# A matrix normalized by VectorE: gate and column factors in one last step, and the diagonal added by TensorE

## The chip, the cores and the metric

The kernel runs on all 8 cores of one Trainium2 chip. Each core takes 512 of the 4096 rows and works by itself. The time is device microseconds of the slowest core; the profile is one execution, shown for that core.

## What is computed

`x` has the shape 8 x 512 x 2048, and each core has one of its 8 items. The reference, cut to what matters:

```python
w = weight[adapter_ids]                        # one of 8 matrices 2048 x 2048 per core
z = einsum('bsi,boi->bso', x, w)               # 512 x 2048 per core

z_norm = z * rsqrt(mean(z * z, axis=-1) + eps)
H_res  = sinkhorn_log((z_norm @ W_res.T).reshape(B, T, 4, 4) + H_res_base)   # 50 iterations, tau 0.1
H_pre  = softmax(z_norm @ W_pre.T + H_pre_base)
H_post = softmax(z_norm @ W_post.T + H_post_base)
g      = sigmoid(gate)
H_res  = (1 - g) * I + g * H_res
zs     = z.reshape(B, T, 4, 512)
y      = einsum('btnc,btn->btc', zs, H_pre) @ W_branch
out    = x + einsum('btij,btjc->btic', H_res, zs) + y * H_post
```

The change concerns the 4 x 4 matrix `H_res` of each row of `z` (of each token): how the last column scaling, the factor g and the (1 - g) on the diagonal are applied.

## The kernel before, in words

**The big product.** `z` is made by TensorE in 32 weight units (4 output streams, 8 units each), fetched by GpSimd's indirect DMAs, split by ScalarE (high part) and VectorE (low part, line 625) and multiplied in three products a chunk (line 909). This takes until about 204 us. Behind unit 10's low part, in pass 0, VectorE writes constants (lines 641 to 666), among them `gate[:, 1:2]` = g, `gate[:, 2:3]` = 1 - g and the masks `select`.

**The chains.** A core's 512 tokens are 4 tiles of 128. Two tiles make a group, and each group has a chain of small VectorE steps (`step`, lines 668 to 800) over 128 partitions x 32 elements (2 tiles x 16 matrix entries), which normalizes the 4 x 4 matrices in 50 iterations. `STEPS` lists them: an iteration is "row sum", "row reciprocal", "scale rows", "column sum", "column reciprocal", "scale columns" (lines 767 to 783; line 774 scales the rows out of a transposed copy `kern_t`, and its result `work` lies transposed, as t, j, i; line 783 scales the columns out of `kern`, as t, i, j). Behind the last iteration come "gated rows" (line 787: times g and the row factors, into `kern`) and "add diagonal" (line 795). `CHAIN`, the number of steps, is 313. Every step waits for the one before it by a semaphore, `chain_step[g]`. VectorE's order (lines 885 to 892): 81 steps of chain 0 by themselves (`ALONE_STEPS`), then a step of chain 0 and one of chain 1 in turn until chain 0 is done, then chain 1 by itself, then `second_blocks`.

**TensorE's order behind the big product** (lines 1148 to 1197) is written by hand. It makes `y`, then for each of 16 output planes a base (`sum_base`: `y` times H_post, plus `x`), seven of them into seven PSUM banks and six into memory by way of ScalarE. Then:

- `spread_matrix(0)` (line 1057): four products with the stationary masks `select`, 32 columns each, which bring chain 0's matrices to where the mixing needs them; it waits for the end of chain 0. In the trace a product of this kind is two passes, each with its weight load.
- ScalarE copies the result (line 516), GpSimd makes the mixing blocks of it (lines 322 to 335), while TensorE runs 18 transposes (`keep_warm`, line 1083) that only keep it busy.
- the first half's mixing (line 1064, 8 planes), with bases for more planes between (lines 1030, 1032); ScalarE copies the results out (line 522).
- a wait for the eighth of those copies, then 14 warm transposes let go by the chain's last eight steps: `WARM_STEPS` waits for `chain_step[1]` at CHAIN - 8 to CHAIN - 1, with two transposes behind each of the first six and one behind each of the last two.
- `spread_matrix(1)`, which waits for the end of chain 1; 12 more warm transposes, while VectorE makes the blocks (`second_blocks`, line 838 on); the second half's mixing (line 1078).

ScalarE and VectorE take the results out, and SyncE's queue stores them. Queues run in program order.

Of the kernel before, what the change touches and what calls it, by code (L numbers as in the profile page):

```python
# [82 lines left out]
ABSORB = ["row sum", "last row reciprocal", "scale rows", "column sum",  # L83
          "last column reciprocal", "add row logs", "add column logs",
          "new row sum", "row reciprocal", "scale rows"] + COLUMNS
MATRIX = ["gated rows", "add diagonal"]
STEPS = (START + COLUMNS + PLAIN * (FIRST_ITERATIONS - 2) + ABSORB
         + PLAIN * (SECOND_ITERATIONS - 1) + MATRIX)
CHAIN = len(STEPS)

HEADS = ["scale heads", "head max", "less head max", "head sum", "head reciprocal",
# [4 lines left out]
def build(nc, xt, xr, wt, ids, wall, base, wb, out):  # L96
    ctx = ExitStack()
    with ctx:
        def sb(name, shape, dt=F32):
            return ctx.enter_context(nc.sbuf_tensor(name, shape, dt))  # L100
# [59 lines left out]
        base_sb = sb("base_sb", [P, NLOGIT + 1])  # L160
        base_z = sb("base_z", [P, NRES])
        gate = sb("gate", [P, 3])
        square_sum = sb("square_sum", [P, TOKENS])
        ones = sb("ones", [P, 1])
        ssq = sb("ssq", [P, TILES, 2])
# [30 lines left out]
        minus_ready, masks_ready = sem("minus_ready"), sem("masks_ready")  # L196
        const_hi, const_ready = sem("const_hi"), sem("const_ready")
        gate_exp, gate_ready = sem("gate_exp"), sem("gate_ready")
        first_hi_ready = sem("first_hi_ready")
        w_hi_ready, w_lo_ready = sem("w_hi_ready"), sem("w_lo_ready")  # L200
        x_hi_ready, x_lo_ready = sem("x_hi_ready"), sem("x_lo_ready")
# [91 lines left out]
        @block.gpsimd  # L293
        def _(pool):
            nc.gpsimd.iota(rows_sb[:], pattern=[[P, UNITS]], base=0,
                           channel_multiplier=1).then_inc(rows_ready, 1)
            nc.gpsimd.memset(ident[:], 0.0).then_inc(ident_zero, 1)
            pool.wait_ge(ident_zero, 1)
            nc.gpsimd.affine_select(out=ident[:], in_=ident[:], compare_op=ALU.not_equal,
                                    fill=1.0, base=0, pattern=[[-1, P]],  # L300
                                    channel_multiplier=1).then_inc(ident_ready, 1)
            nc.gpsimd.memset(ones[:], 1.0).then_inc(ones_ready, 1)
            nc.gpsimd.memset(eps[:], RMS_EPS).then_inc(eps_ready, 1)
            pool.wait_ge(row_of_ready, 1)
            for unit in range(UNITS):
                if unit >= RING:

                    n, u = divmod(unit - RING, PASS_UNITS)
                    if u < PASS_UNITS - 1:
                        pool.wait_ge(unit_done, n * (PASS_UNITS - 1) + u + 1)  # L310
                    else:
                        pool.wait_ge(acc_done, (n + 1) * TILES)
                nc.gpsimd.indirect_dma_start(  # L313
                    w_raw[:, unit % RING, :], None, wt,
                    bass.IndirectOffsetOnAxis(ap=row_of[:, unit:unit + 1], axis=0)
                ).then_inc(w_in[unit % RING], 16)

            tt = nc.gpsimd.tensor_tensor
            pool.wait_ge(rows_turned, JOBS)
            pool.wait_ge(spread_copied, 1)  # L320
            pool.wait_ge(masks_ready, 3)
            tt(first_spread[:], first_spread[:], same_stream[:].unsqueeze(1).unsqueeze(1)
               .to_broadcast([P, QUARTERS, GROUP_TILES * STREAMS, STREAMS]), ALU.mult
               ).then_inc(first_own_step, 1)
            pool.wait_ge(first_own_step, 1)
            tt(first_pairs[:], first_spread[:, :, :, 0:2], first_spread[:, :, :, 2:4], ALU.add
               ).then_inc(first_own_step, 1)
            pool.wait_ge(first_own_step, 2)
            tt(first_own[:].unsqueeze(3), first_pairs[:, :, :, 0:1], first_pairs[:, :, :, 1:2],
               ALU.add).then_inc(first_own_step, 1)  # L330
            pool.wait_ge(first_own_step, 3)
            for t in range(GROUP_TILES):
                for q in range(0, QUARTERS, 2):
                    block_of(tt, mix_block, t, first_own, slice(q, q + 2)
                             ).then_inc(mix_block_ready, 1)
# [271 lines left out]
        def _(dve):  # L607
# [33 lines left out]
            def constants():  # L641
                dve.wait_ge(const_hi, 2)
                tt(wall_sb[:, :, NLOGIT:2 * NLOGIT], wall_raw[:],
                   wall_sb[:, :, 0:NLOGIT].bitcast(F32), ALU.subtract).then_inc(const_ready, 1)
                tt(wb_sb[:, 1, :, :], wb_raw[:], wb_sb[:, 0, :, :].bitcast(F32), ALU.subtract
                   ).then_inc(const_ready, 1)
                dve.wait_ge(ident_ready, 1)
                tt(pair_sum[:], ident[0:2 * NLOGIT, 0:NLOGIT],
                   ident[0:2 * NLOGIT, NLOGIT:2 * NLOGIT], ALU.add).then_inc(const_ready, 1)
                by_quarter = ident[:].rearrange("p (j k) -> p j k", j=STREAMS)  # L650
                reduce(same_stream[:], by_quarter, AX, ALU.add).then_inc(masks_ready, 1)
                reduce(same_token[:], ident[:].rearrange("p (j k) -> p k j", j=STREAMS), AX,
                       ALU.add).then_inc(masks_ready, 1)
                nc.vector.tensor_copy(select[:], by_quarter.unsqueeze(2).to_broadcast(
                    [P, QUARTERS, STREAMS, QUARTER])).then_inc(masks_ready, 1)
                dve.wait_ge(gate_exp, 1)
                scalars(base_z[:], base_sb[:, 0:NRES], 1.0 / TAU, None, ALU.mult
                        ).then_inc(gate_ready, 1)

                scalars(gate[:, 1:2], gate[:, 0:1], 1.0, None, ALU.add).then_inc(gate_ready, 1)  # L660
                dve.wait_ge(gate_ready, 2)
                nc.vector.reciprocal(gate[:, 1:2], gate[:, 1:2]).then_inc(gate_ready, 1)
                dve.wait_ge(gate_ready, 3)
                scalars(gate[:, 2:3], gate[:, 1:2], -1.0, 1.0, ALU.mult, ALU.add
                        ).then_inc(gate_ready, 1)
                dve.wait_ge(gate_ready, 4)

            def step(g):

# [16 lines left out]
                def flat(k):  # L686
                    return vec[g][:, k, :]
# [87 lines left out]
                elif what == "column sum":  # L775
                    ins = reduce(small(B), work_t, AX, ALU.add)  # L776
                elif what == "column reciprocal":
                    ins = nc.vector.reciprocal(flat(B), flat(B))  # L778
                elif what == "scale columns":
                    if kern_due[g]:  # L780
                        dve.wait_ge(act_done[g], asked[g])
                        kern_due[g] = False
                    ins = tt(work_r, kern_r, by_columns(B), ALU.mult)  # L783

                elif what == "gated rows":
                    rows = "p (r j) -> p r j"
                    ins = nc.vector.scalar_tensor_tensor(
                        out=kernel_g.rearrange(rows, j=STREAMS),
                        in0=work_g.rearrange(rows, j=STREAMS), scalar=gate[:, 1:2],
                        in1=flat(A).unsqueeze(2).to_broadcast(  # L790
                            [P, GROUP_TILES * STREAMS, STREAMS]), op0=ALU.mult, op1=ALU.mult)
                elif what == "add diagonal":
                    diagonal = kernel_g.rearrange("p (t f) -> p t f", f=NRES)[
                        :, :, 0:NRES:STREAMS + 1]
                    ins = scalars(diagonal, diagonal, gate[:, 2:3], None, ALU.add)
                ins.then_inc(chain_step[g], 1)
                done[g] += 1
                asked[g] += asks
# [98 lines left out]
        def _(pe):  # L897
# [148 lines left out]
                    pe.wait_ge(y_copied, GROUP_TILES + m + 1)  # L1046
                sum_base(n, turn_ps[m % 2], True).then_inc(base_summed, 1)

            def spread_matrix(g):
                if g > 0:  # L1050
                    pe.wait_ge(spread_copied, 1)
                pe.wait_ge(chain_step[g], CHAIN)
                pe.wait_ge(masks_ready, 3)
                width = GROUP_TILES * NRES
                for q in range(QUARTERS):
                    place = (g * QUARTERS + q) * width
                    mm = nc.tensor.matmul(logit_ps[:, place:place + width],
                                          select[:, q, :, :].rearrange("p j k -> p (j k)"),
                                          kern[g][:], start=True, stop=True)
                mm.then_inc(kern_spread, 1)  # L1060

            def mix_first(n):
# [113 lines left out]
            pe.wait_ge(base_ready, PLANES - ADDED)  # L1176
            begin(len(mix_bank) - 2)
            begin(len(mix_bank) - 1)
            spread_matrix(0)
            pe.wait_ge(spread_copied, 1)  # L1180
            keep_warm(WARM_BLOCKS, logit_ps)
# [5 lines left out]
            for n in range(GROUP_PLANES, ADDED):  # L1187
                begin(n)

            pe.wait_ge(first_out, GROUP_PLANES)  # L1190
            for left in range(WARM_STEPS, 0, -1):
                pe.wait_ge(chain_step[1], CHAIN - left)
# [44 lines left out]
```

## Time and profile before

| | |
|---|---|
| median of 3 runs | 293.93 us (293.6 to 293.96) |
| the profiled execution | 293.86 us |
| its span, slowest core (core 2) | 291.9 us |
| spans of the 8 cores | 283.5 to 291.9 us |
| TensorE, VectorE, ScalarE, GpSimd busy | 277.6, 159.3, 107.1, 37.3 us |
| granted TensorE clock from 50 us on | 1.00 |

Times in the trace are microseconds from the span's start on core 2. PE is TensorE's matmuls and PEld its weight loads, which run beside them; DVE is VectorE, ACT ScalarE, POOL GpSimd. A timeline row is start, length, engine, line, operation, tile written <- tiles read, shape, and how many like it are merged; what stands in brackets is the idle time ahead of it and what ended it. The length of a matmul holds its drain, so rows of one engine overlap.

### The profile page before, as it was taken

How to read it: one execution, taken by the hardware profiler on the slowest of the kernel's cores; microseconds unless marked ns; L12 is line 12 of the kernel's file. 1: busy time of each engine (PE TensorE's matmuls, PEld its weight loads, DVE VectorE, ACT ScalarE, POOL GpSimd, SP SyncE). 2: the span in 40 equal slices, each digit the busy share in tenths (PEclk: the TensorE clock that was granted, in tenths of full speed). 3: DMA queues.
4: the chain of work that ended last, by engine and by line, in shares of the span. 5: the costliest groups of instructions: out<-in, count | busy, mean ns of one | idle time of the engine just before them, and what ended most of it. 6: DMA issues, size and time to landing. Idle time of an engine off the chain costs nothing.

```text
span 291.9 us, 3722 instructions; the slowest of 8 cores (283.5 to 291.9 us)
## 1 busy us (share of the span) xinstructions
PE 277.6 (95%) x1273; PEld 215.2 (74%) x1273; DVE 159.3 (55%) x733; ACT 107.1 (37%) x192; POOL 37.3 (13%) x48
## 2 busy tenths in 40 slices
PE   7089999999999999999999999999999999999995
PEld 7078888888888888888888778887898955445472
DVE  0144696335333018215008400686899999998855
ACT  2045586073241055223038413164637603313310
POOL 2711311211211121121110000000000000004000
PEclk9669999999999999999999999999999999999999
DMA  2799992231242223223212000000793891001507
GB/s 72 207 318 327 339 329 99 83 135 72 72 146 72 72 92 128 72 77 126 86 72 72 0 2 0 0 2 1 290 354 79 201 207 29 0 1 70 217 23 267
DMA packets 9570, 35.10 MB, mean 120 GB/s; under 512 B 1616, under 2 KB 1744, under 8 KB 8400
## 3 DMA queue, kind: packets, MB, share of 16 engines
q1 hardware_dynamic: 4944, 18.09, 20.2%
q0 software_dynamic: 4608, 16.78, 16.8%
q8 instruction: 10, 0.16, 0.3%
q14 instruction: 8, 0.07, 0.1%
HBM read 26.47 MB, written 4.19 MB: 105 GB/s over the span
## 4 chain that ended last, share of the span: by engine, by line
PE 92%; DMA 5%; ACT 1%; DVE 1%; issue 0%; DVEq 0%
PE acc L909 56%; PE turn_ps L999 5%; PE acc L1104 5%; PE turn_ps L1019 4%; DMA w_raw<-wt,row_of 3%; PE turn_ps L1030 2%; PE turn_ps L1032 2%; PE acc L1030 2%; PE acc L1032 2%; DMA ids_sb<-ids 2%; PE acc L1078 2%; PE acc L1064 2%; PE acc L939 1%; PE acc L1083 1%; PE logit_ps L948 1%; PE logit_ps L945 1%
## 5 line engine op out<-in xcount | busy, mean ns | idle before, releaser
L625 DVE TENSOR_TENSOR w_lo<-w_raw,w_hi 128x1024 fp32r<-128x1024 f32 x32 | 38.5, 1221 | 55.2 <-ACT w_hi L357 48.4
L909 PE MATMUL acc<-x_hi,w_hi 128*128 128x512 f32 x176 | 68.6, 390 | 0.0
L909 PE MATMUL acc<-x_hi,w_lo 128*128 128x512 f32 x176 | 68.5, 389 | 0.0
L909 PE MATMUL acc<-x_lo,w_hi 128*128 128x512 f32 x176 | 68.5, 389 | 0.0
L313 POOL DMA_INDIRECT w_raw<-wt,row_of x32 | 33.1, 1035 | 119.0 <-PE acc L909 100.4
L909 PEld LDWEIGHTS acc<-x_hi,w_hi 128*128 128x128 f32 x176 | 33.0, 188 | 7.6
L909 PEld LDWEIGHTS acc<-x_hi,w_lo 128*128 128x128 f32 x176 | 33.0, 188 | 7.0
L909 PEld LDWEIGHTS acc<-x_lo,w_hi 128*128 128x128 f32 x176 | 33.0, 188 | 7.0
L357 ACT ACTIVATE w_hi<-w_raw 128x1024 fp32r<-128x1024 f32 x31 | 31.8, 1049 | 3.3 <-DMA w_raw<-wt,row_of 3.3
L909 PE MATMUL acc<-w_hi,x_hi 128*128 128x512 f32 x64 | 25.6, 400 | 0.0
L909 PE MATMUL acc<-w_hi,x_lo 128*128 128x512 f32 x64 | 25.0, 390 | 0.0
L909 PE MATMUL acc<-w_lo,x_hi 128*128 128x512 f32 x64 | 25.0, 390 | 0.0
L367 ACT ACTIVATE cond<-acc 128x512 f32<-128x512 f32 x12 | 7.2, 598 | 42.6 <-PE acc L909 42.6
L632 DVE TENSOR_TENSOR cond_t<-cond,cond_t 128x512 fp32r<-128x512 f32 x12 | 8.3, 694 | 26.1 <-ACT cond_t L375 26.1
L769 DVE RECIPROCAL vec<-vec 128x8 f32<-128x8 f32 x98 | 19.5, 199 | 0.8
L778 DVE RECIPROCAL vec<-vec 128x8 f32<-128x8 f32 x98 | 19.5, 199 | 0.8
L783 DVE TENSOR_TENSOR work<-kern,vec 128x32 f32<-128x32 f32 x98 | 19.0, 194 | 0.9
L774 DVE TENSOR_TENSOR work<-kern_t,vec 128x32 f32<-128x32 f32 x98 | 18.9, 192 | 0.8
L375 ACT ACTIVATE cond_t<-cond 128x512 fp32r<-128x512 f32 x12 | 7.5, 625 | 30.9 <-PE logit_ps L948 30.9
L776 DVE TENSOR_REDUCE vec<-work 128x8 f32<-128x32 f32 x100 | 18.4, 184 | 0.8
L767 DVE TENSOR_REDUCE vec<-work 128x8 f32<-128x32 f32 x96 | 17.6, 184 | 0.8
L619 DVE TENSOR_TENSOR x_lo<-x_raw,x_hi 128x1024 fp32r<-128x1024 f32 x8 | 9.8, 1224 | 11.2 <-ACT x_hi L344 11.0
(164 smaller groups left out, 355.7 us busy)
## 6 DMA issues: line engine op xcount, KB each, us to landing
x_raw<-xt SPq DMA_DIRECT2D x8, 512.0 KB, 12.5
planes<-xr SPq DMA_DIRECT2D x4, 1024.0 KB, 9.9
grouped<-cond_rows SPq DMA_DIRECT2D x12, 256.0 KB, 5.9
out<-planes SPq DMA_DIRECT2D x4, 512.0 KB, 2.6
out<-planes SPq DMA_DIRECT2D x8, 256.0 KB, 2.0
wb_raw<-wb SPq DMA_DIRECT2D x1, 1024.0 KB, 18.8
grouped<-cond_last SPq DMA_DIRECT2D x4, 256.0 KB, 14.1
w_raw<-wt,row_of POOLq DMA_INDIRECT x32, 4.1
```

The lines of the kernel that those rows point to most:

```text
L313: nc.gpsimd.indirect_dma_start(w_raw[:, unit % RING, :], None, wt, bass.IndirectOffsetOnAxis(ap=row_of[:, unit:unit + 1], axis=0)).then_in ...
L357: nc.scalar.activation(w_hi[:, unit % RING, :, :], w_raw[:, unit % RING, :].rearrange("p (k c) -> p k c", k=UNIT_CHUNKS), ACT.Copy).then_i ...
L625: tt(w_lo[:, slot, :, :], w_raw[:, slot, :].rearrange("p (k c) -> p k c", k=UNIT_CHUNKS), w_hi[:, slot, :, :].bitcast(F32), ALU.subtract). ...
L767: ins = reduce(small(A), work_r, AX, ALU.add)
L769: ins = nc.vector.reciprocal(flat(A), flat(A))
L774: ins = tt(work_t, kern_c, turned_rows(A), ALU.mult)
L776: ins = reduce(small(B), work_t, AX, ALU.add)
L778: ins = nc.vector.reciprocal(flat(B), flat(B))
L783: ins = tt(work_r, kern_r, by_columns(B), ALU.mult)
L909: mm = nc.tensor.matmul(acc[part][:], halves[a][:, cut], whole[b], start=(chunk == 0 and m == 0), stop=(chunk == CHUNKS - 1 and m == 2))
L999: mm = nc.tensor.matmul(turn_ps[t % 2][:, cols], rows, pre_diag[:, m, j, :], start=(k == 0 and j == 0), stop=(k == STREAM_CHUNKS - 1 and j ...
L1104: mm = nc.tensor.matmul(acc[part][:], stationary, moving, start=(m == 0 and chunk == 0), stop=False)
```

## The change

Each chain ends two steps sooner. The last "scale columns" and "gated rows" become one step, "gated columns", which multiplies the row-scaled (transposed) matrix by g and the column factors; the result lies transposed in `kern`, and the spread reads it back in the order t, i, j. "add diagonal" goes: a constant matrix `gate_diag` with 1 - g on the diagonals is written once, and four products with it open the accumulation that the four products of each spread close. They stand ahead of the wait for the chain; for group 1 they stand ahead of the wait for the first half's copies and of the warm transposes.

```diff
-MATRIX = ["gated rows", "add diagonal"]
+END = ["row sum", "row reciprocal", "scale rows", "column sum", "column reciprocal",
+       "gated columns"]
 STEPS = (START + COLUMNS + PLAIN * (FIRST_ITERATIONS - 2) + ABSORB
-         + PLAIN * (SECOND_ITERATIONS - 1) + MATRIX)
+         + PLAIN * (SECOND_ITERATIONS - 2) + END)
 CHAIN = len(STEPS)
...
+        gate_diag = sb("gate_diag", [P, GROUP_TILES, NRES])
...
             nc.gpsimd.memset(eps[:], RMS_EPS).then_inc(eps_ready, 1)
+            nc.gpsimd.memset(gate_diag[:], 0.0).then_inc(diag_zero, 1)
             pool.wait_ge(row_of_ready, 1)
...
                 dve.wait_ge(gate_ready, 4)
+                dve.wait_ge(diag_zero, 1)
+                dve.wait_ge(ones_ready, 1)
+                scalars(gate_diag[:, :, 0:NRES:STREAMS + 1],
+                        ones[:].unsqueeze(2).to_broadcast([P, GROUP_TILES, STREAMS]),
+                        gate[:, 2:3], None, ALU.mult).then_inc(diag_ready, 1)
...
-                elif what == "gated rows":
-                    rows = "p (r j) -> p r j"
+                elif what == "gated columns":
+                    rows = "p (r i) -> p r i"
                     ins = nc.vector.scalar_tensor_tensor(
-                        out=kernel_g.rearrange(rows, j=STREAMS),
-                        in0=work_g.rearrange(rows, j=STREAMS), scalar=gate[:, 1:2],
-                        in1=flat(A).unsqueeze(2).to_broadcast(
+                        out=kernel_g.rearrange(rows, i=STREAMS),
+                        in0=work_g.rearrange(rows, i=STREAMS), scalar=gate[:, 1:2],
+                        in1=flat(B).unsqueeze(2).to_broadcast(
                             [P, GROUP_TILES * STREAMS, STREAMS]), op0=ALU.mult, op1=ALU.mult)
-                elif what == "add diagonal":
-                    diagonal = kernel_g.rearrange("p (t f) -> p t f", f=NRES)[
-                        :, :, 0:NRES:STREAMS + 1]
-                    ins = scalars(diagonal, diagonal, gate[:, 2:3], None, ALU.add)
...
-            def spread_matrix(g):
+            def spread_part(g, q, matrix, first, last):
+                width = GROUP_TILES * NRES
+                place = (g * QUARTERS + q) * width
+                return nc.tensor.matmul(logit_ps[:, place:place + width],
+                                        select[:, q, :, :].rearrange("p j k -> p (j k)"),
+                                        matrix, start=first, stop=last, skip_group_check=True)
+
+            def spread_diagonal(g):
+
                 if g > 0:
                     pe.wait_ge(spread_copied, 1)
+                pe.wait_ge(masks_ready, 3)
+                pe.wait_ge(diag_ready, 1)
+                for q in range(QUARTERS):
+                    spread_part(g, q, gate_diag[:].rearrange("p t f -> p (t f)"), q == 0, False)
+
+            def spread_matrix(g):
                 pe.wait_ge(chain_step[g], CHAIN)
-                pe.wait_ge(masks_ready, 3)
-                width = GROUP_TILES * NRES
                 for q in range(QUARTERS):
-                    place = (g * QUARTERS + q) * width
-                    mm = nc.tensor.matmul(logit_ps[:, place:place + width],
-                                          select[:, q, :, :].rearrange("p j k -> p (j k)"),
-                                          kern[g][:], start=True, stop=True)
+                    matrix = kern[g][:].rearrange("p (t j i) -> p t i j", j=STREAMS, i=STREAMS)
+                    mm = spread_part(g, q, matrix, False, True)
                 mm.then_inc(kern_spread, 1)
...
             begin(len(mix_bank) - 1)
+            spread_diagonal(0)
             spread_matrix(0)
...
                 begin(n)
 
+            spread_diagonal(1)
             pe.wait_ge(first_out, GROUP_PLANES)
             for left in range(WARM_STEPS, 0, -1):
                 pe.wait_ge(chain_step[1], CHAIN - left)
```

## Rows read from the trace of the kernel before

**Rows 1.** The page: span, then busy time, share and instructions of each engine.
```profile
span 291.9 us, 3722 instructions; the slowest of 8 cores (283.5 to 291.9 us)
...
PE 277.6 (95%) x1273; PEld 215.2 (74%) x1273; DVE 159.3 (55%) x733; ACT 107.1 (37%) x192; POOL 37.3 (13%) x48
```

**Rows 2.** Busy time by stretch: PE, PEld, DVE, ACT, POOL; TensorE's clock, DMA share, GB/s.
```profile
262.00:277.40 15.40, 15.03 (x56) 7.94 (x54) 13.20 (x65) 5.05 (x9) 3.32 (x7) 1.00 0.34 137
277.40:281.50 4.10, 4.10 (x35) 3.72 (x34) 2.54 (x12) 0.00 (x0) 0.00 (x0) 1.00 0.02 4
```

**Rows 3.** Timeline of TensorE's matmuls: start, length, line, count; 261 us to 280 us.
```profile
261.00 1.02 PE L1032 MATMUL turn_ps<-planes,ident 128*128 128x512 f32 x2
261.86 0.97 PE L1057 MATMUL logit_ps<-kern,select 128*128 128x32 f32 x8
...
265.27 3.67 PE L1064 MATMUL acc<-grouped,mix_block 128*128 128x512 f32 x8
...
276.51 1.02 PE L1032 MATMUL acc<-planes,ident 128*128 128x512 f32 x2
277.40 1.89 PE L1083 MATMUL acc<-ident 128*128 128x128 f32 x14
279.28 1.05 PE L1057 MATMUL logit_ps<-kern,select 128*128 128x32 f32 x8
```

**Rows 4.** Timeline of TensorE's weight loads in the first spread and behind it.
```profile
262.08 0.30 PEld L1057 LDWEIGHTS logit_ps<-kern,select 128*128 128x128 f32 x2
...
262.53 0.19 PEld L1057 LDWEIGHTS logit_ps<-kern,select 128*128 128x128 f32 x1
...
263.19 1.95 PEld L1083 LDWEIGHTS logit_ps<-ident 128*128 128x128 f32 x18 [0.48 <-ACT first_spread L516]
```

**Rows 5.** Timeline of VectorE at the end of chain 1.
```profile
277.06 0.19 DVE L783 TENSOR_TENSOR work<-kern,vec 128x32 f32<-128x32 f32 x1
...
278.43 0.19 DVE L783 TENSOR_TENSOR work<-kern,vec 128x32 f32<-128x32 f32 x1
278.65 0.25 DVE L787 SCALAR_TENSOR_TENSOR kern<-work,gate,vec 128x32 f32<-128x32 f32 x1
278.94 0.23 DVE L795 TENSOR_SCALAR kern<-kern,gate 128x8 f32<-128x8 f32 x1
...
280.42 0.29 DVE L838 TENSOR_TENSOR spread_kern<-logit_ps,same_stream 128x128 f32<-128x128 f32 x1 [1.25 <-PE logit_ps L1057]
```

**Rows 6.** Timeline of ScalarE: the eighth output copy of the first half.
```profile
274.13 0.60 ACT L522 ACTIVATE planes<-acc 128x512 f32<-128x512 f32 x1 [1.98 <-PE acc L1064]
```

**Rows 7.** Timeline of VectorE with both chains in turn, and chain 0's last step.
```profile
245.99 0.18 DVE L774 TENSOR_TENSOR work<-kern_t,vec 128x32 f32<-128x32 f32 x1
...
247.36 0.18 DVE L774 TENSOR_TENSOR work<-kern_t,vec 128x32 f32<-128x32 f32 x1
...
259.50 0.24 DVE L795 TENSOR_SCALAR kern<-kern,gate 128x8 f32<-128x8 f32 x1
```

**Rows 8.** Lines 730, 735 and 425: small reads in order and across (ns min/median/max).
```profile
L730 DVE TENSOR_REDUCE vec<-logit x2: 186/186/186, 185.2 to 206.7; 128x8 f32<-128x32 f32 x2
...
L735 DVE TENSOR_REDUCE vec<-work x2: 207/208/209, 185.7 to 207.2; 128x8 f32<-128x32 f32 x2
...
L425 ACT ACTIVATE kern_t<-shifted x2: 257/260/263, 186.1 to 207.7; 128x32 f32<-128x32 f32 x2
...
L425 ACT ACTIVATE kern<-shifted x2: 212/214/215, 186.3 to 207.8; 128x32 f32<-128x32 f32 x2
```

**Rows 9.** Timelines of the start (GpSimd), of VectorE's and ScalarE's stretch after the constants.
```profile
1.57 0.10 POOL L303 MEMSET eps<- 128x1 f32 x1
...
6.08 1.13 POOL L313 DMA_INDIRECT w_raw<-wt,row_of  x1 [4.41 <-DVE row_of L862]
...
52.82 1.22 DVE L625 TENSOR_TENSOR w_lo<-w_raw,w_hi 128x1024 fp32r<-128x1024 f32 x1
...
57.46 0.60 ACT L367 ACTIVATE cond<-acc 128x512 f32<-128x512 f32 x1 [7.80 <-PE acc L909]
```

More of the change, by code:

```diff
@@ L198, in build @@
         gate_exp, gate_ready = sem("gate_exp"), sem("gate_ready")
+        diag_zero, diag_ready = sem("diag_zero"), sem("diag_ready")
         first_hi_ready = sem("first_hi_ready")
```

## The prediction

> **What bounds the kernel now.** I began with the page: TensorE is busy for 277.6 of 291.9 us, VectorE for 159.3 [rows 1]. That share says nothing yet of the end of the kernel, where VectorE's two chains run, so I took the end apart. The stretches show TensorE at its upper clock level (2.4 GHz, granted 1.00) on both sides of 277.4 us, busy for 15.03 of 15.40 us before it and for all 4.10 us behind it [rows 2]. Then I read TensorE's timeline against VectorE's.
>
> Two places matter. The first is the spread of chain 0's matrix. Its four products (eight passes, two to a product) start at 261.86 us, right at the end of the passes ahead of them (two of 0.43 us from 261.00) [rows 3]; chain 0 had ended at 259.50 + 0.24 = 259.74 us [rows 7]. So the chain is 2.1 us early here and TensorE's own queue sets the start. What follows hangs on this spread: ScalarE's copy, 18 warm transposes whose weights load from 263.19, the mixing products from 265.27, and so on to 277.37, where the array is free (the second of the two passes from 276.51 starts 0.43 us behind the first and streams for 0.43) [rows 3, 4]. In this stretch TensorE idles for only 0.37 us, and what it waits for then is the copy, which itself follows the spread [rows 2, 4].
>
> The second place is the end of chain 1. There 14 warm transposes, let go in eight instalments by the chain's last steps, run from 277.40, and the second spread starts at 279.28, just behind the chain's end at 278.94 + 0.23 = 279.17 [rows 3, 5]. It looks as if VectorE alone sets this point. But the transposes have work of their own. Eighteen weight loads in a row take 1.95 us, of which the last is 0.14: a pitch of (1.95 - 0.14) / 17 = 0.107 [rows 4]. I take 0.11, as for the spread (below); 14 of them make 1.54 us. TensorE, free at 277.37, could not have started the spread before 278.91. Its slack to the 279.28 seen is **0.37 us**, and no more. The eighth copy of the first half, for which it also waits, ended at 274.73 [rows 6].
>
> **The change part by part.** Each chain loses two steps: "scale columns" and "gated rows" become one step of the same form as the latter, and "add diagonal" goes. The chain's length falls from 313 to 311, and chain 0 still runs 81 steps by itself ahead of chain 1. So two pairs of steps leave the part where both run in turn: a full iteration of both is 12 instructions in 247.36 - 245.99 = 1.37 us, 0.114 each [rows 7], and four of them are **0.46 us**. The last 81 steps of chain 1 still run alone. They lose the diagonal (279.17 - 278.94 = 0.23) and hold one ordinary step more: six steps take 278.43 - 277.06 = 1.37, so 0.228 each [rows 5]. Nothing changes there. VectorE would be done at 279.17 - 0.46 = 278.71.
>
> TensorE gains four products with the constant matrix ahead of each spread, in program order before the wait for the chain. They have the shape of the spread's products: the same stationary masks, 32 columns. Two weight loads of the spread take 0.30 us together, one takes 0.19, so the pitch is 0.11 and eight passes are **0.88 us** [rows 4]. From the other side, eight passes from start to end are 0.97 us with the drain in it [rows 3]. I take 0.88, since what counts is how much later the next pass starts.
>
> The first four stand behind a full queue, at a point where chain 0 is already over. Nothing hides them: in the changed kernel chain 0 is earlier still. The first spread, the copy, the mask arithmetic on GpSimd, the warm transposes and the first half's mixing all move 0.88 us back. The second four stand behind the first half's last products and ahead of the warm transposes. Their cover would be the wait for chain 1, and of that only the 0.37 us is left. The waits for steps 8 to 1 before the chain's end will all be fulfilled when TensorE gets there, so the transposes run without gaps.
>
> Worked out: the array is free at 277.37 + 0.88 = 278.25; the diagonal products take it to 279.13, the transposes to 280.67, against a spread start of 279.28. That is 1.76 - 0.37 = 1.39 us later. A spread that follows other passes ended 0.97 us behind its first start and one that starts from rest 1.05 [rows 3], so 0.08 comes back: **+1.31 us** at the spread's end. VectorE's work on the blocks, the second half's products and the stores hang on this point and move with it; between it and VectorE's next instruction, at 280.42, lies nothing else [rows 5]. The 0.46 us that the chains save lengthens VectorE's wait, and no more.
>
> The small edits I cost at nothing. GpSimd's clearing of the constant (a clearing of one column is 0.10 us) stands ahead of the weight fetches, in an idle time of 4.41 us in which GpSimd waits for VectorE's row numbers [rows 9]; without that cover it would be some 0.1 us. VectorE's writing of the diagonal has the form of the old diagonal step, 0.24 us [rows 7], and its two new waits are for things long done; queued behind it is the low part of weight unit 11. This is written from 52.82 to 54.04, and TensorE only ends pass 0 at about 57.46, with three more units ahead of this one [rows 9]. TensorE's two added waits ahead of the first four products are for constants of the same stretch, over 200 us old.
>
> One cost has no row. The matrix now lies transposed, and the spread reads its moving side across, every fourth element. No matmul of this trace reads so. The nearest rows are small operations over the same 32 elements. VectorE's maximum takes 186 ns read in order and 208 across, ScalarE's exponential 214 written and read in order and 260 across [rows 8]: 22 to 46 ns more for 32 elements. A pass has a place of 110 ns, which 32 columns don't fill: 512 columns take 430 [rows 3], so 32 take 27. Even 27 + 46 = 73 ns stays under the weight load's 110. I take nothing. If it did come on top, 16 x 0.046 = 0.74 us are the upper end that these rows give; a gain I exclude, since the columns are the same ones in a worse order.
> The Trainium skill (SBUF — State Buffer, the paragraph on SBUF cachelines under the port layout) speaks against this reading order: lines are 16 bytes, and every access that moves to a new line pays a penalty, which a step of four fp32 elements does each time. The rows of VectorE and ScalarE agree; for TensorE no row here shows it, and by the rule the time would come out as in B below.
>
> The 0.11 us of a pass can also be doubted, since the four added products are so narrow. The row says 0.11 at 32 columns, and 0.107 for a transpose of 128 columns [rows 4], so it isn't the columns that set it.
> The Trainium skill (TensorE: Matmul & The Clock Gate, the section on the back-to-back issue gap) puts matmuls of 1 to 64 columns at a floor of about 25 ns apart; by that alone the 16 added passes would be an estimated 0.40 us and the sum close to nothing. The trace does not agree for products that each load their own weights.
>
> **The sum.** 291.9 + 1.3 = 293.2 us of span. This execution took 293.86 us, 1.96 more than its span, so 293.86 + 1.31 = **295.2 us**. The median of the runs shown is 293.93, 0.07 above it, which changes nothing. A measurement of this kernel can tell about 0.2% from no change, 0.59 us: the forecast is slower by 0.43%.
>
> **The rivals.**
> A, the forecast, with errors of the pitch and of the slack: 294.8 to 295.6. Chance 0.67.
> B: reading across makes a pass longer than its weight load. If it doubled each of the 16 passes of the two spreads, both on the path, that would be another 1.76 us: 296.9; by the 0.74 above, 295.9. For it: the dearer rows of two engines. Against: the room in a pass. Chance 0.09.
> C: only one of the two groups is exposed, because the first finds a hole that I don't see. Then 0.88 - 0.37 - 0.08 = 0.43: 294.3, no change that can be told. Against: 15.03 of 15.40 us busy, and the start of the spread right behind other passes. Chance 0.10.
> D, the other side: the chain bounds and TensorE's added work hides. It decides where the added passes fit in 0.37 us, that is under 0.37 / 16 = 23 ns each. Even at no cost TensorE can't start the spread before 278.91, so the gain ends at 0.37, not 0.46: 293.5. For it: the spread does start right behind the chain today. Against: the measured 110 ns. Chance 0.05.
> E: passes are set by a floor of issue and not by their weight loads. With 0.40 us added, TensorE is ready at 278.91 + 0.40 = 279.31: 293.9. Against: the same row as for D. The 0.40 is the estimate from the Trainium skill's page above. Chance 0.05.
> F: the start moves. The cores' spans run from 283.5 to 291.9 us [rows 1], and a shifted start could let the slowest core be a better one, by up to 8.4 us. Against: the runs of before lie within 293.6 to 293.96, and the edit at the start lies in an idle time. Chance 0.04.
>
> **How the numbers follow.** The predicted time is A's, 295.2. The range takes in A, C at 294.3 with 0.2 for the spread of the runs, and B as far as the rows' own price and a little more: 294.1 to 296.2, leaving out D, E, F and the top of B, some 0.18. Faster by over 0.2% is F: 0.04. Within 0.2% are C, D and E: 0.20. Slower is A and B: 0.76.
>
> **What would show it.** The changed kernel's profile should have 16 more passes of 32 columns, in two groups of eight. The first mixing product should start some 0.9 us later than the 265.27 - 261.00 of before, counted from the last base product ahead of the first spread. Chain 1 should end about 0.5 us earlier while the second spread starts about 1.4 us later, so that the two are some 2 us apart instead of 0.1; the 14 transposes should follow each other at 0.11; and VectorE's wait ahead of line 838's work should grow from 1.25 to about 3 us. It would be wrong if the second spread still started right behind the chain (D, E), if the first spread's start moved by less than 0.8 (C), or if the spread's own eight passes took clearly over 0.97 us (B).

## The result, and the profile after

The changed kernel takes 295.31 us (median of 6 runs) against 294.0 of the kernel before (6 runs): ratio 1.004, interval 1.0025 to 1.0055, so slower by 0.7 to 1.6 us. The prediction was 295.2, range 294.1 to 296.2.

The page of the changed kernel, its profiled execution 294.52 us long (core 5 the slowest):

```profile
span 292.5 us, 3752 instructions; the slowest of 8 cores (285.0 to 292.5 us)
...
PE 278.4 (95%) x1289; PEld 216.7 (74%) x1289; DVE 158.9 (54%) x730; ACT 107.0 (37%) x192; POOL 37.5 (13%) x49
```

TensorE has the 16 passes more (1289 against 1273), VectorE three instructions fewer (730 against 733): four steps gone, the constant's writing added. The times of the two profiled executions can't be subtracted, as the stage that is compared began 0.56 us sooner in this one. I measure from a point ahead of all that the change touches there: **T**, the start of ScalarE's sixth base copy (line 510 before, 514 after). ScalarE in the kernel before, then in the changed one:

```profile
257.67 0.60 ACT L510 ACTIVATE planes<-turn_ps 128x512 f32<-128x512 f32 x1 [1.12 <-PE turn_ps L1032]
262.87 0.28 ACT L516 ACTIVATE first_spread<-logit_ps 128x128 f32<-128x128 f32 x1 [4.60 <-PE logit_ps L1057]
```

```profile
257.11 0.60 ACT L514 ACTIVATE planes<-turn_ps 128x512 f32<-128x512 f32 x1 [1.12 <-PE turn_ps L1037]
263.20 0.28 ACT L520 ACTIVATE first_spread<-logit_ps 128x128 f32<-128x128 f32 x1 [5.50 <-PE logit_ps L1057]
```

T is 257.67 and 257.11. The copy of the first spread starts at T + 5.20 before and at T + 6.09 after. This is the first group of products, 0.89 us. Then TensorE's matmuls and VectorE's end of chain 1 in the changed kernel (line 1057 holds both kinds of spread product, told apart by what they read; 1098 are the warm transposes, 1079 the mixing):

```profile
260.43 1.02 PE L1037 MATMUL turn_ps<-planes,ident 128*128 128x512 f32 x2
261.29 0.97 PE L1057 MATMUL logit_ps<-gate_diag,select 128*128 128x32 f32 x8
262.10 1.06 PE L1057 MATMUL logit_ps<-kern,select 128*128 128x32 f32 x8
...
265.56 3.67 PE L1079 MATMUL acc<-grouped,mix_block 128*128 128x512 f32 x8
...
276.78 1.02 PE L1037 MATMUL acc<-planes,ident 128*128 128x512 f32 x2
277.64 0.97 PE L1057 MATMUL logit_ps<-gate_diag,select 128*128 128x32 f32 x8
278.45 1.73 PE L1098 MATMUL acc<-ident 128*128 128x128 f32 x14
280.01 0.98 PE L1057 MATMUL logit_ps<-kern,select 128*128 128x32 f32 x8
```

```profile
277.92 0.25 DVE L796 SCALAR_TENSOR_TENSOR kern<-work,gate,vec 128x32 f32<-128x32 f32 x1
281.09 0.29 DVE L843 TENSOR_TENSOR spread_kern<-logit_ps,same_stream 128x128 f32<-128x128 f32 x1 [2.92 <-PE logit_ps L1057]
```

Against [rows 3, 5] the reader is to see three things. The products start where the passes ahead of them end, both times (261.29, 277.64), and take 0.81 us to the next start. The 14 transposes run without gaps, 1.56 us. And chain 1 is over at 278.17, T + 21.06, while the second spread starts at 280.01, T + 22.90. Before it was T + 21.50 and T + 21.61. The chain is 0.44 us sooner and the spread 1.29 later; VectorE's wait for the spread has grown from 1.25 to 2.92 us.

Some cores give a test of their own. On core 4 chain 1 ends still sooner; VectorE's last step, then TensorE's transposes and spread there:

```profile
270.47 0.25 DVE L796 SCALAR_TENSOR_TENSOR kern<-work,gate,vec 128x32 f32<-128x32 f32 x1
```

```profile
271.69 1.73 PE L1098 MATMUL acc<-ident 128*128 128x128 f32 x14
273.25 0.99 PE L1057 MATMUL logit_ps<-kern,select 128*128 128x32 f32 x8
```

T is 250.34 on this core, so the chain ends at T + 20.38, 0.68 us sooner than on core 5, and the spread starts at T + 22.91 all the same. On all eight cores it starts at T + 22.90 to 22.92, with chain ends from T + 20.38 to 21.07. (On cores 1, 2 and 4 the chain ends at T + 20.38 to 20.55, where all cores of the kernel before have 21.45 to 21.50; why it is that early there is open.)

### The profile page after: what moved, and what is told of

It reads as the page before. It is cut to its first block, busy times and chain, and to the rows that moved or that the text cites. A ratio compares the mean times of both kernels' runs of the same rounds, so it can differ in the third digit from the quotient of the medians.

```text
span 292.5 us, 3752 instructions; the slowest of 8 cores (285.0 to 292.5 us)
## 1 busy us (share of the span) xinstructions
PE 278.4 (95%) x1289; PEld 216.7 (74%) x1289; DVE 158.9 (54%) x730; ACT 107.0 (37%) x192; POOL 37.5 (13%) x49
## 4 chain that ended last, share of the span: by engine, by line
PE 92%; DMA 4%; ACT 1%; DVE 1%; issue 0%; DVEq 0%
PE acc L914 56%; PE turn_ps L1004 5%; PE acc L1119 5%; PE turn_ps L1024 4%; DMA w_raw<-wt,row_of 3%; PE turn_ps L1035 2%; PE turn_ps L1037 2%; PE acc L1035 2%; PE acc L1037 2%; DMA ids_sb<-ids 2%; PE acc L1093 2%; PE acc L1079 1%; PE acc L944 1%; PE logit_ps L1057 1%; PE acc L1098 1%; PE logit_ps L953 1%
```

## The experiments

The changed kernel is the base unless another is named. Distances are from T on the slowest core. The second spread's start agrees over the cores of a kernel within 0.06 us, but for the last two versions, where it comes 0.2 to 0.7 us sooner on the two cores whose chain 1 ends early. Ratios are to the kernel before.

| kernel | chain 1 ends | second spread starts | ratio (interval) |
|---|---|---|---|
| before | 21.50 | 21.61 | 1 |
| changed | 21.06 | 22.90 | 1.004 (1.0025 to 1.0055) |
| no_diagonal | 20.96 | 21.17 | 0.9983 (0.9968 to 0.9999) |
| in_order | 21.07 | 22.90 | 1.0049 (1.0031 to 1.0067) |
| first_covered | 20.95 | 22.01 | 1.0011 (0.9997 to 1.0026) |
| second_covered | 21.06 | 22.06 | 1.0025 (1.0012 to 1.0037) |
| both_covered | 20.96 | 21.17 | 0.9992 (0.9978 to 1.0007) |
| before_products | 21.61 | 22.94 | 1.0058 (1.0042 to 1.0073) |
| after_no_warm | 21.06 | 21.35 | 0.9993 (0.9979 to 1.0006) |
| covered_no_warm | 20.96 | 21.10 | 1.0038 (1.0022 to 1.0053) |
| covered_fewer | 20.97 | 21.03 | 0.9979 (0.9968 to 0.999) |

**The shorter chains alone (no_diagonal).**

```diff
-            spread_diagonal(0)
...
-            spread_diagonal(1)
...
-                    mm = spread_part(g, q, matrix, False, True)
+                    mm = spread_part(g, q, matrix, q == 0, True)
```

> The changed kernel without the eight products with the constant matrix, so the (1 - g) on the diagonal is left out of the matrix; the shorter chains stay. I count from T, the start of ScalarE's sixth base copy, to the start of the second spread: 21.61 us in the kernel before, 22.90 in the changed one. Theory (TensorE's order is what costs): the products gone, TensorE's own work allows the spread at 21.24, 0.37 us sooner than before and 1.66 sooner than the changed kernel; time near 293.6 us, 0.1% under before. Rival (the chain alone bounds): the chain ends at T + 21.1, spread 0.1 us behind it. Rival (the products cost nothing, something else in the change does, the reading across or the start): the spread stays near 22.9 and the time near 295.3.

TensorE, then VectorE (T is 257.49):

```profile
277.13 1.69 PE L1098 MATMUL acc<-ident 128*128 128x128 f32 x14
278.66 0.99 PE L1057 MATMUL logit_ps<-kern,select 128*128 128x32 f32 x8
```

```profile
278.20 0.25 DVE L796 SCALAR_TENSOR_TENSOR kern<-work,gate,vec 128x32 f32<-128x32 f32 x1
279.74 0.29 DVE L843 TENSOR_TENSOR spread_kern<-logit_ps,same_stream 128x128 f32<-128x128 f32 x1 [1.29 <-PE logit_ps L1057]
```

Without the products the whole loss is gone. The spread starts 0.44 us sooner than before, at T + 21.17, and 0.21 behind the chain's end at 278.45. The 14 transposes, 1.53 us from start to start, still set it: on core 4 the chain ends at T + 20.27, and the spread starts at T + 21.17 there too. So the kernel before had 0.44 us of slack in TensorE, where the prediction had 0.37.

**The reading order (in_order).**

```diff
-                    matrix = kern[g][:].rearrange("p (t j i) -> p t i j", j=STREAMS, i=STREAMS)
+                    matrix = kern[g][:]
```

> The changed kernel, but the spread reads the matrix in memory order instead of across; the matrices come out transposed. Theory: a pass is as long as its weight load, so nothing changes: T to the second spread 22.9 us, the eight passes of the second spread 0.98 us, time as the changed kernel, 1.004 of before. Rival (reading across costs): the first spread's eight passes fall from 1.06 us to 0.97 or less and the time by 0.1 to 1.8 us.

TensorE, the first group of products and the first spread behind it:

```profile
262.02 0.97 PE L1057 MATMUL logit_ps<-gate_diag,select 128*128 128x32 f32 x8
262.83 1.06 PE L1057 MATMUL logit_ps<-kern,select 128*128 128x32 f32 x8
```

The second spread starts at T + 22.90 as in the changed kernel, and the spreads' eight passes take 1.06 and 0.98 us as there. Reading 32 columns across costs nothing that shows. Rival B is out, though one of its signs, a spread clearly over 0.97 us, did appear in the changed kernel: the 1.06 us are there in either reading order.

**Where the products stand (first_covered, second_covered, both_covered).** The first group goes ahead of a wait in which TensorE idles, the second takes the place of warm transposes:

```diff
+            spread_diagonal(0)
             pe.wait_ge(base_ready, PLANES - ADDED)
             begin(len(mix_bank) - 2)
             begin(len(mix_bank) - 1)
-            spread_diagonal(0)
             spread_matrix(0)
             pe.wait_ge(spread_copied, 1)
-            keep_warm(WARM_BLOCKS, logit_ps)
+            keep_warm(WARM_BLOCKS - 8, logit_ps)
+            spread_diagonal(1)
...
-            spread_diagonal(1)
             pe.wait_ge(first_out, GROUP_PLANES)
```

> The changed kernel with both groups of products moved: the first four ahead of TensorE's wait for the sixth base copy (idle there for 0.69 us and the copy's lead), the second four behind 10 of the 18 warm transposes ahead of the mixing, in place of the other 8. Theory: both are hidden, TensorE's time to the second spread is that of the kernel before with the chain shorter: T to the second spread 21.25, time near 293.6, 0.1% under before and 0.55% under the changed kernel. Rival (the products cost wherever they stand): 22.9 and 295.3. Rival (one only is hidden): about 22.1 and 294.4.

> The changed kernel with only the first four products moved, ahead of TensorE's wait for the sixth base copy. Both groups covered gave T to the second spread 21.17 us on every core, against 22.90 in the changed kernel. Theory: each group alone is worth its eight passes, 0.81 to 0.88 us, so T to the second spread is 22.05 to 22.09 and the time near 294.5 us. Rival (the two groups are not alike, one of them is worth nearly all of the 1.73): 21.2 or 22.9.

> The changed kernel with only the second four products moved, behind 10 of the 18 warm transposes and in place of the other 8. Theory: as the run with the first four moved, T to the second spread 22.05 to 22.09 us, first spread's copy still at T + 6.1 (T + 5.2 in the kernel before), time near 294.5 us. Rival: 21.2 or 22.9.

TensorE with both groups moved (T is 258.45):

```profile
258.25 0.97 PE L1057 MATMUL logit_ps<-gate_diag,select 128*128 128x32 f32 x8
...
263.99 1.31 PE L1098 MATMUL logit_ps<-ident 128*128 128x128 f32 x10 [0.37 <-ACT first_spread L520]
265.14 0.98 PE L1057 MATMUL logit_ps<-gate_diag,select 128*128 128x32 f32 x8
...
278.10 1.69 PE L1098 MATMUL acc<-ident 128*128 128x128 f32 x14
279.62 0.98 PE L1057 MATMUL logit_ps<-kern,select 128*128 128x32 f32 x8
```

The first group runs at 258.25, beside the copy that TensorE waits for; 10 transposes and the second group take the time of 18. With both moved the spread is back at T + 21.17, exactly as without the products, so the diagonal costs nothing up to this point. One group moved gives T + 22.01 and 22.06: each is worth 0.84 to 0.89 us, and 0.89 + 0.84 = 1.73 is the whole way from 22.90 to 21.17. Rival C, one group hidden already, is out. The timed ratios, 1.0011 and 1.0025, lie on both sides of the 1.0017 expected (294.5 / 294.0), and both intervals hold it.

**The products alone (before_products).** In the kernel before:

```diff
+            def spread_extra(g):
+                if g > 0:
+                    pe.wait_ge(spread_copied, 1)
+                pe.wait_ge(masks_ready, 3)
+                for q in range(QUARTERS):
+                    nc.tensor.matmul(logit_ps[:, 256 + q * 32:256 + (q + 1) * 32],
+                                     select[:, q, :, :].rearrange("p j k -> p (j k)"),
+                                     select[:, q, 0, :], start=True, stop=True)
...
+            spread_extra(0)
             spread_matrix(0)
...
+            spread_extra(1)
             pe.wait_ge(first_out, GROUP_PLANES)
```

> The kernel before with the added products alone: four products with the same masks and 32 columns of them as the moving side ahead of each spread, into columns of the bank that nothing reads. Chains, gating and diagonal step as before. Theory: the shorter chains are worth nothing in the changed kernel, so this one is as slow as it: chain 1 ends at T + 21.5 as before, the second spread starts at T + 22.9, time near 295.3 us, ratio 1.004. Rival (the changed kernel's time is a sum of a loss and the chains' 0.44 us): T to the second spread 23.3, time near 295.8.

TensorE's first spread (line 1066), then its transposes (line 1092) and second spread, and VectorE's last step (T is 258.06):

```profile
263.06 1.06 PE L1066 MATMUL logit_ps<-kern,select 128*128 128x32 f32 x8
...
279.44 1.73 PE L1092 MATMUL acc<-ident 128*128 128x128 f32 x14
281.00 0.98 PE L1066 MATMUL logit_ps<-kern,select 128*128 128x32 f32 x8
```

```profile
279.43 0.24 DVE L795 TENSOR_SCALAR kern<-kern,gate 128x8 f32<-128x8 f32 x1
```

The chain ends 0.55 us later from T than in the changed kernel, and the spread starts at T + 22.94 instead of 22.90. The first spread takes 1.06 us here too, in a kernel that reads nothing across. The chains' 0.44 us are worth nothing behind the longer queue. The sum of loss and gain would have been 23.3.

**The transposes (after_no_warm, covered_no_warm, covered_fewer).** The first two drop them, the last has 11:

```diff
                 pe.wait_ge(chain_step[1], CHAIN - left)
-                keep_warm(2 if left > 2 else 1, acc[0])
```

```diff
-                keep_warm(2 if left > 2 else 1, acc[0])
+                keep_warm(2 if left > 5 else 1, acc[0])
```

> The changed kernel without the 14 warm transposes ahead of the second spread; the eight passes of the second group stand in their place. Theory: the transposes are on the path, and without them the second spread follows the products at T + 21.35, 1.55 us sooner than in the changed kernel; TensorE has no idle time there, so the granted clock stays at 1.00, and the time is near 293.9 us. Rival (the clock falls to 1.2 GHz as in the covered version without transposes, where it fell on 5 of 8 cores behind an idle time of some 1.4 us): the granted clock of the last 9 us near 0.8 on most cores and the time near 295.

```profile
278.26 0.97 PE L1057 MATMUL logit_ps<-gate_diag,select 128*128 128x32 f32 x8
279.07 1.06 PE L1057 MATMUL logit_ps<-kern,select 128*128 128x32 f32 x8
```

The spread follows the products at once, T being 257.72: 279.07 is T + 21.35, the 1.55 us sooner that were expected. The granted clock is 1.00 from 2 us ahead of the spread to 9 us behind its start, on every core. Where the products stood is not wrong in itself; keeping the transposes behind them was.

> As the version with both groups covered, and without the 14 warm transposes ahead of the second spread. Theory: TensorE then has no work of its own there, and the spread starts 0.1 us behind the end of chain 1, at T + 21.16: time near 293.5 us, at most 0.1 us under the version with the transposes. Rival (the idle time of some 1.5 us costs clock): granted clock of the last 14 us under 1.00, the mixing passes of the second half longer than 0.43 us each, and the time 1 to 6 us longer.

The expectation of the run above speaks of 5 of 8 cores here; it was 4. TensorE on core 1, then stretches of that core (busy time of PE, PEld, DVE, ACT, POOL, then the granted clock, DMA share, GB/s):

```profile
277.12 1.02 PE L1037 MATMUL acc<-planes,ident 128*128 128x512 f32 x2
279.44 1.06 PE L1057 MATMUL logit_ps<-kern,select 128*128 128x32 f32 x8 [1.30 <-DVE kern L796]
280.33 2.25 PE L1098 MATMUL acc<-ident 128*128 128x128 f32 x12
282.38 3.71 PE L1093 MATMUL acc<-grouped,late_block 128*128 128x512 f32 x6
```

```profile
279.40:281.40 2.00, 1.96 (x16) 1.99 (x17) 0.74 (x3) 0.00 (x0) 0.00 (x0) 0.88 0.00 0
281.40:284.90 3.50, 3.50 (x10) 2.15 (x9) 1.27 (x4) 0.57 (x1) 0.00 (x0) 0.58 0.00 0
284.90:291.00 6.10, 5.49 (x13) 2.09 (x11) 4.03 (x6) 0.62 (x2) 0.00 (x0) 1.00 0.69 257
```

The spread starts only 0.14 us behind the chain's end, as the theory had it, but the rival was right on the time. Behind an idle time of 1.30 us the clock falls: 0.88, then 0.58 (1.2 GHz for most of it), then 1.00 again. The 12 transposes behind the spread take 2.25 us and six mixing passes 3.71, in the changed kernel 1.51 and 2.84. It fell on cores 1 to 4, each behind 1.30 or 1.31 us of idle time. It stayed at 1.00 on cores 0 and 7, with the same 1.30 us, and on cores 5 and 6, where the chain ended early and TensorE idled for only 0.62. The transposes of core 0:

```profile
273.64 1.51 PE L1098 MATMUL acc<-ident 128*128 128x128 f32 x12
```

> As the version with both groups covered, with 11 warm transposes ahead of the second spread in place of 14 (two behind each of three steps, one behind each of the last five). There the second spread starts 0.21 us behind the chain's end, with 14. Theory (TensorE's own work is still the later one by 0.1 us): the spread starts 0.11 to 0.15 us behind the chain's end, at T + 21.1, granted clock 1.00, time 0.06 us under the version with 14, which timed rounds can't tell, and 0.15% under before. Rival (11 are too few for the clock): granted clock under 1.00 in the last 9 us on some cores and the time 1 us longer.

TensorE and VectorE (T is 257.45):

```profile
277.09 1.42 PE L1098 MATMUL acc<-ident 128*128 128x128 f32 x11
278.48 1.09 PE L1057 MATMUL logit_ps<-kern,select 128*128 128x32 f32 x8
```

```profile
278.17 0.25 DVE L796 SCALAR_TENSOR_TENSOR kern<-work,gate,vec 128x32 f32<-128x32 f32 x1
```

The chain ends at 278.42 and the spread starts 0.06 behind it; two cores with an early chain (T + 20.3) start at T + 20.85, which shows that TensorE's own work now allows that much. The clock is 1.00 on every core up to 9 us behind the spread's start. Of the versions that compute everything this is the only one whose interval lies below the kernel before, by 0.1 to 0.3%; against the changed one it is 0.9979 / 1.004, 0.6% less.

**What reading across costs by itself (across_wide).** The 18 warm transposes give way to six products of 512 columns that nothing reads:

```diff
-            keep_warm(WARM_BLOCKS, logit_ps)
+            for _ in range(2):
+                nc.tensor.matmul(logit_ps[:], stat, whole, start=True, stop=True)
+            for _ in range(2):
+                nc.tensor.matmul(logit_ps[:], stat, whole.rearrange("p (a b) -> p b a", b=4),
+                                 start=True, stop=True)
+            for _ in range(2):
+                nc.tensor.matmul(logit_ps[:], stat, whole.rearrange("p (a b) -> p b a", b=16),
+                                 start=True, stop=True)
```

> The changed kernel with the 18 warm transposes ahead of the mixing replaced by six products of 512 columns whose result nothing reads: two with the moving side in memory order, two across with a step of 4 elements, two with a step of 16. A look at what reading across costs TensorE where the passes are long. In order a pass takes 0.43 us. Theory of the prediction's bound (across costs 0.7 to 1.4 ns an element, 22 to 46 ns in 32, more than a pass of 512 can hide): 0.36 to 0.74 us more a pass. Rival (a matmul's moving side is read across at no cost, so the in-order run could not have shown any): 0.43 us in all six.

It ran once, in 301.4 us. Weight loads (each starts as the pass ahead of its own begins, so the distance of two is a pass; line 1200 in order, 1202 step 4, 1205 step 16):

```profile
264.52 0.19 PEld L1200 LDWEIGHTS logit_ps<-select 128*128 128x128 f32 x1 [0.24 <-issue]
264.95 0.19 PEld L1202 LDWEIGHTS logit_ps<-select 128*128 128x128 f32 x1 [0.24 <-issue]
...
266.26 0.21 PEld L1202 LDWEIGHTS logit_ps<-select 128*128 128x128 f32 x1 [0.69 <-issue]
267.16 0.21 PEld L1202 LDWEIGHTS logit_ps<-select 128*128 128x128 f32 x1 [0.69 <-issue]
268.06 0.21 PEld L1205 LDWEIGHTS logit_ps<-select 128*128 128x128 f32 x1 [0.69 <-issue]
268.96 0.21 PEld L1205 LDWEIGHTS logit_ps<-select 128*128 128x128 f32 x1 [0.69 <-issue]
269.82 0.21 PEld L1205 LDWEIGHTS logit_ps<-select 128*128 128x128 f32 x1 [0.65 <-issue]
```

A pass in order is 0.43 us (264.52 to 264.95), with step 4 it is 0.90 (266.26 to 267.16), with step 16 it is 0.86 (268.96 to 269.82). That is 0.47 us more for 512 columns, 0.92 ns a column, inside the bound that the prediction took from VectorE and ScalarE. For 32 columns it makes 29 ns, and 27 + 29 = 56 ns still fits under a weight load's 110, which agrees with in_order's showing nothing. That a narrow pass pays the same price a column is an estimate from the wide ones, not measured.
The Trainium skill (SBUF — State Buffer, the paragraph on SBUF cachelines) says that every access to a new 16-byte line pays a penalty; the trace agrees where a pass is long, 2.1 times; at 32 columns no run here shows a penalty.

## Why the prediction came out right

- **TensorE's slack at the second spread.** Predicted 0.37 us, measured 0.44 by no_diagonal (21.61 - 21.17). From the last base passes ahead of the transposes to the spread it is 0.39 (279.28 - 276.51 = 2.77 before, 279.62 - 277.24 = 2.38 in both_covered). The other 0.05 lies ahead of the mixing. There GpSimd's first operation behind the copy took 0.46 us before and 0.40 in both_covered, which I name as likely, not as shown.
- **The products' length.** Predicted 0.88 for each group, measured 0.89 and 0.84 in what follows them. From a group's start to the next start it is only 0.81; the first spread behind it took 0.08 us longer (1.06 against 0.98 with the group moved away), and the transposes behind the second 0.03 (1.56 against 1.53). So the 0.88 was right in size and wrong in its make-up, and that part is luck. The prediction also had every spread behind other passes at 0.97; behind a group of products it is 1.06 in every version that has one there, in either reading order. Why is open. A floor of issue (rival E) is out: the passes come 0.10 us apart. The Trainium skill (TensorE: Matmul & The Clock Gate, back-to-back issue gap) has its 25 ns for matmuls without weight loads between them; the same section says that in a stream of weight loads and matmuls both set the spacing. The trace agrees with that: eight products' passes, each with a weight load, took 0.81 us.
- **The chains.** Predicted 0.46 us sooner, measured 0.44; worth nothing here, shown by before_products and by core 4.
- **The second spread behind other passes.** 0.08 us back was predicted; 1.05 became 0.98.
- **The sum.** Predicted +1.31 us at the spread's end. VectorE's next instruction came at T + 23.98 against T + 22.75: +1.23. The 0.08 are mostly the slack. The medians say +1.31, with 0.7 to 1.6 around it; that they meet the forecast to the hundredth is luck, the mechanism is not.
- **Rivals.** A holds. D, the chain as the bound, holds only once both groups are covered and the transposes are fewer. F, a moved start, didn't show in the medians. The clearing of the constant lay in GpSimd's wait (4.43 us there, 4.41 before).
- **What I had not seen.** The prediction treated the slack as fixed. But what leaves so little of it are transposes that compute nothing, and after_no_warm shows that the added products could have taken their place.

## What to carry to other kernels

An engine that seems to wait for another may be filled with work of its own: add up that work before counting on the wait as cover. Work that is moved off a chain belongs into a hole of the engine that takes it, or in place of filler, and not at the end of its queue just ahead of the wait. Filler that holds a clock up is a budget: new work counts against it, and both together must still end before the chain does.

## What the hardware showed that I had not expected

In one execution of covered_no_warm, six cores had an idle time of 1.30 us of TensorE, with eight short passes and transposes behind it. On four of them the granted clock then went from 2.4 to 1.2 GHz, on two it did not, and neither did it on the two cores with 0.62 us of idle time. Without the transposes but also without the idle time (after_no_warm) it fell on no core. The fall costs about 1.5 us: the four cores end at T + 35.19 to 35.26, the two with the same idle time and no fall at T + 33.66 and 33.74, and both_covered's slowest at T + 33.75. With 11 transposes in that place it fell on no core of the profiled execution.
